# Row projection begun a block ahead, and a reordered prelude, in a one-core graph attention kernel

## The edit

In the main part the rows are prepared two blocks ahead and projected one block ahead, after steps 1 and 2. `qa` lies over `h_pair` and `hT` in place of `x_in` and `h_pair`. In the prelude the merged weights are made in another order, the values are transposed two tiles ahead, the key scale is found for each half of the keys by itself, and key splitting has three buffers and begins at value tile 6. The diff, cut to its core:

```diff
-        qa = kib(178, 8, "p (s n) -> p s n", s=8)
-        qa_cols = kib(178, 4, "p (r g f n) -> p r g f n", r=2, g=2, f=2)
+        qa = kib(182, 8, "p (s n) -> p s n", s=8)
+        qa_cols = kib(182, 4, "p (r g f n) -> p r g f n", r=2, g=2, f=2)
-        KJ = (190, 159)
+        KJ = (190, 159, 45)
+        KEY_TOP = (3, 16)
         def kjob_at(i):
-            return [j for j in range(8) if 9 + (3 * j) // 2 == i]
+            return [((i - 6) // 2, (i - 6) % 2)] if 6 <= i < 22 else []
...
             def load_x(pair):
-                sp.wait_ge(s_qlo, 2 * pair)
+                sp.wait_ge(s_c, pair)
                 sp.dma_start(x_in, x_p[pair]).then_inc(s_x, 16)
...
-                if B < NR - 1:
-                    transpose_h(B + 1)
...
+                if B < NR - 1:
+                    store_q(B + 1)
                 transpose_p(B - 1, 3)
                 store_row(B - 1, 0)
                 load_row(B, 0)
-                if B < NR - 1:
-                    store_q(B + 1)
                 if B < NR - 2:
-                    load_x(B + 2)
+                    transpose_h(B + 2)
+                if B < NR - 3:
+                    load_x(B + 3)
...
             v_transpose(0)
+            v_transpose(1)
             for i in range(V_EARLY):
-                v_transpose(i + 1)
+                v_transpose(i + 2)
                 v_product(i)
-                if i == 5:
+                if i == 4:
                     pe.wait_ge(s_hT, 16)
                     pe.wait_ge(s_alo, DT)
                     for f in range(DT):
                         project(0, f)
...
                     if B < NB:
                         scores(B, step)
-                    if B < NR - 1 and step == 5:
-                        for f in range(2, DT):
-                            project(B + 1, f)
...
-                    if B < NR - 1 and step == 4:
-                        pe.wait_ge(s_hT, 16 * (B + 2))
-                        pe.wait_ge(s_q32, DT * (B + 1))
-                        if B == 0:
-                            pe.wait_ge(s_vlo, V_EARLY)
-                        for f in range(2):
+                    if B < NR - 1 and step in (1, 2):
+                        if step == 1:
+                            pe.wait_ge(s_hT, 16 * (B + 2))
+                            pe.wait_ge(s_q32, DT * (B + 1))
+                            if B == 0:
+                                pe.wait_ge(s_vlo, V_EARLY)
+                        for f in (2 * step - 2, 2 * step - 1):
                             project(B + 1, f)
... (ScalarE, steps of a block)
                     if step == 2:
+                        store_o(B - 2, 1)
                         if job:
-                            relu(B + 1)
-                        store_o(B - 2, 1)
+                            q_out(B + 1, 0)
                     if step == 3:
+                        if job:
+                            q_out(B + 1, 1)
+                            q_hi(B + 1, 0)
                     if step == 4:
+                        if job:
+                            q_hi(B + 1, 1)
                     if step == 5:
-                        if job:
-                            q_out(B + 1, 0)
-                            q_out(B + 1, 1)
                     if step == 6:
-                        if job:
-                            q_hi(B + 1, 0)
                     if step == 7:
-                        if job:
-                            q_hi(B + 1, 1)
+                        if B < NR - 2:
+                            relu(B + 2)
... (VectorE, steps of a block)
                     if step == 1:
-                        if job:
-                            row_scales(B + 1)
                     if step == 2:
-                        if job:
-                            h_lo(B + 1)
                     if step == 3:
                         if job:
-                            h_dots(B + 1)
+                            q_sums(B + 1)
+                            q_lo(B + 1, 0)
                     if step == 4:
+                        if job:
+                            q_lo(B + 1, 1)
                     if step == 5:
                         weights(B - 1)
+                        if B < NR - 2:
+                            row_scales(B + 2)
                     if step == 6:
-                        if job:
-                            q_sums(B + 1)
-                            q_lo(B + 1, 0)
                     if step == 7:
-                        if job:
-                            q_lo(B + 1, 1)
+                        if B < NR - 2:
+                            h_lo(B + 2)
+                            h_dots(B + 2)
```

More of the change, by code:

```diff
@@ L140, in adjacency_attention @@
         sc_q = sb("sc_q", [P, 5])
-        sc_k = sb("sc_k", [P, 5])
-        bound_sq = sb("bound_sq", [P, 2])
+        sc_k = [sb(f"sc_k{i}", [P, 5]) for i in range(2)]
+        bound_sq = sb("bound_sq", [P, 3])
         v_alpha = sb("v_alpha", [P, 1])
         inv_pv = sb("inv_pv", [P, 1])
-        inv_qk = sb("inv_qk", [P, 1])
+        inv_qk = sb("inv_qk", [P, 2])
         q_alpha = sb("q_alpha", [P, 1])
@@ L216, in adjacency_attention @@
         s_vld = [sem(f"s_vld{i}") for i in range(2)]
[L218 to L223, removed]
+        s_kin = [sem(f"s_kin{i}") for i in range(3)]
+        s_kt = [sem(f"s_kt{i}") for i in range(3)]
+        s_ktj = [sem(f"s_ktj{i}") for i in range(3)]
+        s_khi = [sem(f"s_khi{i}") for i in range(3)]
+        s_klo = [sem(f"s_klo{i}") for i in range(3)]
+        s_kT = [sem(f"s_kT{i}") for i in range(3)]
         s_kTa = sem("s_kTa")
@@ L380, in _ @@
             load_key(2)
+            transpose_h(0)
             load_key(3)
-            transpose_h(0)
-            for s in range(4, 8):
-                load_key(s)
+            sp.wait_ge(s_rows_ps, 3)
+            sp.wait_ge(s_asq, DT)
+            load_kjob(kjob_tile(2), 2)
+            load_key(4)
+            load_key(5)
+            load_x(1)
             store_v(0)
[L386 to L389, removed]
             store_q(0)
-            load_x(1)
-            store_v(1)
             for j in range(8):
+                if j == 1:
+                    load_key(6)
                 transpose_kjob(j)
+                if j and j + 2 < 8:
+                    next_kjob(j + 2)
+                if j == 0:
+                    store_v(1)
                 if j == 2:
+                    load_key(7)
                     store_v(2)
@@ L398, in _ @@
                     store_v(3)
+                    for u in range(2):
+                        sp.wait_ge(s_ksq_a, 14 + 2 * u)
+                        sp.wait_ge(s_ksq_d, 14 + 2 * u)
+                        load_adj(0, u)
+                if j == 6:
+                    transpose_h(1)
+                    load_x(2)
             def transpose_p(b, j):
@@ L553, in _ @@
                 last.then_inc(s_c_ps, 1)
[L555 to L559, removed]
             pe.wait_ge(s_csq, DT)
@@ L563, in _ @@
             pe.wait_ge(s_wq, 16)
[L564 to L567, removed]
             pe.wait_ge(s_wk, 16)
[L569 to L576, removed]
             for e in range(DT):
-                if e < 3:
-                    pe.wait_ge(s_rows, (1, 2, 4)[e])
-                else:
+                if e == 3:
                     pe.wait_ge(s_fro, 1)
@@ L586, in _ @@
                 last.then_inc(s_a_ps, 1)
+            pe.wait_ge(s_rep, 3)
             pe.wait_ge(s_clo, DT)
-            pe.wait_ge(s_rows, 5)
+            for f in range(DT):
+                for j in range(DT):
+                    nc.tensor.matmul(bank[6][:, f:f + 1], wk_sb[:, j, f * P:(f + 1) * P], b_cols[:, 0, j:j + 1],
+                                     start=(j == 0), stop=(j == DT - 1))
+            for j in range(DT):
+                last = nc.tensor.matmul(bank[6][:, DT:DT + 1], b_rep[:, 0, j, :], b_cols[:, 1, j:j + 1],
+                                        start=(j == 0), stop=(j == DT - 1))
+            last.then_inc(s_rows_ps, 1)
+            for j in range(DT):
+                last = nc.tensor.matmul(bank[4][:, :], b_rep[:, 1, j, :], wq_sb[:, j, :],
+                                        start=(j == 0), stop=(j == DT - 1))
+            last.then_inc(s_rows_ps, 1)
             pe.wait_ge(s_asq, DT)
+            pe.wait_ge(s_rows, 3)
             nc.tensor.matmul(bank[7][:, 0:2 * DT], ones, sq_sums[:, 1:3, :].rearrange("p i f -> p (i f)"),
@@ L593, in _ @@
             pe.wait_ge(s_vcol, 1)
-            nc.tensor.matmul(bank[4][0:1, 0:P], top_col[:, 0:1], ident, start=True, stop=True).then_inc(s_vcolT, 1)
+            nc.tensor.matmul(bank[6][0:1, 0:P], top_col[:, 0:1], ident, start=True, stop=True).then_inc(s_vcolT, 1)
+            pe.wait_ge(s_bm, 16)
+            for i in range(DT):
+                nc.tensor.matmul(bank[5][:, :], b_rep[:, 2, i, :], wmT[:, i, :], start=(i == 0), stop=False)
```

(152 more changed lines are left out.)

181 lines of the change are left out of this document (86 added, 95 removed).

## The computation

```python
h = relu(layernorm(x))                        # (4096, 512)
q = h @ Wq.T + bq                             # (4096, 512)
k = key @ Wk.T + bk                           # (4096, 512)
v = value @ Wv.T + bv                         # (4096, 512)
scores = q @ k.T / 64 * adj                   # (4096, 4096)
scores = where(abs(scores) < 1e-5, -1e9, scores)
out = x + (softmax(scores) @ v) @ Wm.T + bm
```

## Where the time went without the edit

| | |
|---|---|
| median of 3 runs | 1667.38 us (1658.52 to 1667.54) |
| profiled execution | 1665.99 us, span 1664.2 us |
| TensorE (PE) busy | 1524.6 us, 92% |
| VectorE (DVE) busy | 1147.1 us, 69% |
| ScalarE (ACT) busy | 687.4 us, 41% |
| share of the chain that ended last | PE 54%, DVE 20%, issue 4%, DMA 3%, ACT 2% |

### One profiled run, no edit

The page is one execution under the profiler, slowest core; times in us unless marked ns, Lnnn a source line. Parts: engine busy times, 40 slices in busy tenths (PEclk is TensorE's granted clock), DMA queues, the critical chain, the costliest instruction groups (busy, mean ns, idle before and its releaser), DMA issues.

```text
span 1664.2 us, 19239 instructions
## 1 busy us (share of the span) xinstructions
PE 1524.6 (92%) x7190; PEld 723.4 (43%) x7190; DVE 1147.1 (69%) x1939; ACT 687.4 (41%) x868; POOL 122.0 (7%) x103
## 2 busy tenths in 40 slices
PE   8676797899998998999899999999999999999998
PEld 4342353344444444444444444344444444444443
DVE  2854477766768767768666765677777777777775
ACT  2453344444444445444444433333443433334332
POOL 0102200100101001010100100000100001011000
PEclk9888899999999999999999999999999999999999
DMA  9378617656575665767647589856666666676655
GB/s 357 88 247 178 138 38 181 149 132 154 138 190 147 162 163 133 171 160 190 157 126 163 139 252 275 244 161 174 168 162 170 178 183 180 172 179 173 167 135 114
DMA packets 425392, 282.31 MB, mean 170 GB/s; under 512 B 363601, under 2 KB 363601, under 8 KB 425042
## 3 DMA queue, kind: packets, MB, share of 16 engines
q1 hardware_dynamic: 425298, 281.07, 64.5%
HBM read 147.86 MB, written 42.99 MB: 115 GB/s over the span
## 4 chain that ended last, share of the span: by engine, by line
PE 54%; DVE 20%; issue 4%; DMA 3%; ACT 2%; SPq 1%; DVEq 0%; ACTq 0%
PE bank L653 26%; PE bank L711 24%; PE bank L626 4%; DVE arena L1243 3%; DVE arena L1216 2%; DVE arena L1228 2%; DMA arena<-arena 2%; DVE arena L1225 2%; DVE arena L1130 2%; DVE arena L1201 1%; ACT arena L800 1%; DVE bn L1084 1%; DVE arena L1193 1%; ACT arena L896 1%; DMA arena<-k_scr 1%
## 5 line engine op out<-in xcount | busy, mean ns | idle before, releaser
L711 PE MATMUL bank<-arena 128*128 128x512 f16 x3072 | 707.5, 380 | 8.5 <-DMA arena<-arena 8.4
L653 PE MATMUL bank<-arena 128*128 128x512 f16 x2688 | 647.1, 389 | 67.5 <-DVE arena L1130 53.6
L711 PEld LDWEIGHTS bank<-arena 128*128 128x128 f16 x3072 | 302.0, 98 | 375.0 <-DMA arena<-arena 10.9
L653 PEld LDWEIGHTS bank<-arena 128*128 128x128 f16 x2688 | 265.0, 100 | 403.7 <-DVE arena L1130 61.0
L874 ACT ACTIVATE arena<-arena 128x1024 f32<-128x1024 f32 x128 | 134.8, 1053 | 403.9 <-DVE arena L1216 403.9
L882 ACT ACTIVATE arena<-arena,neg_max 128x2048 f32<-128x2048 f32 x64 | 128.2, 2002 | 164.6 <-DVE neg_max L1235 164.6
L1216 DVE SCALAR_TENSOR_TENSOR arena<-arena,c_all 128x1024 f32<-128x1024 f32 x128 | 167.6, 1310 | 19.9 <-DVE arena L1201 3.7
L1228 DVE CUSTOM_DVE_ANT_0 arena<-arena 128x1024 f32<-128x1024 f32 x128 | 158.9, 1242 | 19.2 <-DVE arena L1225 1.0
L1189 DVE SCALAR_TENSOR_TENSOR arena<-bank,inv_qk,arena 128x512 f32<-128x512 f32 x64 | 48.0, 751 | 173.6 <-PE bank L653 173.6
L1243 DVE SCALAR_TENSOR_TENSOR arena<-arena 128x1024 f16<-128x1024 f32 x128 | 156.6, 1223 | 6.0 <-ACT arena L896 4.2
L619 PE MATMUL bank<-arena 128*128 128x512 f16 x384 | 104.6, 430 | 44.6 <-DVE arena L1054 40.2
(11 more groups left out here) (163 smaller groups left out, 890.4 us busy)
## 6 DMA issues: line engine op xcount, KB each, us to landing
arena<-in_adj_dram SPq DMA_DIRECT2D x64, 1024.0 KB, 6.0
q_scr<-arena SPq DMA_DIRECT2D x16, 896.0 KB, 4.5
arena<-q_scr SPq DMA_DIRECT2D x16, 896.0 KB, 5.5
arena<-in_L_gnn_value_dram SPq DMA_DIRECT2D x8, 1024.0 KB, 14.3
arena<-in_x_dram SPq DMA_DIRECT2D x16, 512.0 KB, 5.5
arena<-in_L_gnn_key_dram SPq DMA_DIRECT2D x8, 1024.0 KB, 6.8
arena<-in_L_gnn_key_dram SPq DMA_DIRECT2D x32, 256.0 KB, 3.0
o_scr<-arena SPq DMA_DIRECT2D x32, 256.0 KB, 2.8
```

Of the source, the lines that this page charges most:

```text
L653: ins = nc.tensor.matmul(bank[target][:, :], q7[b % 2][:, hq, qo, f * P:(f + 1) * P], k7[u][:, :, ko, hk, f, :], start=(first and i == 0), ...
L711: last = nc.tensor.matmul(bank[O_BANK + r][:, :], pT[j % 2][:, hp, q % 2 * 4 + k, :], v16[:, t, hv, :], start=(t == 0 and i == 0), stop=(t ...
```

## Measured

New time over old: 0.9341, so faster.

The kernel after took 1555.73 us, the median of 4 runs (1554.57 to 1557.76), against 1666.68 us before: a ratio of 0.9341, with a 95% interval of 0.9312 to 0.937. The change saved 111 us.

The account below looks back on a forecast made before the run. TensorE was taken as the bound, busy 631 of 640 us in the main part's second half but waiting in the first half and prelude. 1667 - 65 (main part) - 33 (prelude) = 1569 us, range 1540 to 1606 us.

Parts of the forecast that it names:

- The wait and the slow restart: Start of 15 main-part blocks: TensorE's 3.65 us wait for the split and 1.4 us slower matmuls go, saving 75 us.
- The 10 us taken back for new short waits: Main part: row scales in step 5 and transposition due before step 1 cost 10 us, leaving 65 us gain.
- The prelude, 33 us: Prelude: transposing two tiles ahead hides the low-part round trip; 33 us saved, about half of two losses.
- The other side: Projection before step 2 waits 7.3 us for late rows; 15 blocks lose 55 us, 1722 us; slower by over 1%: 0.03.

## Review

### Why the prediction was right, and which of its terms were off

**The main cause.** In both kernels the rows of a block are projected during the block before it. The change moves that from steps 4 and 5 to steps 1 and 2, and the split that VectorE makes of the projected rows from steps 6 and 7 to steps 3 and 4. Before, TensorE stood still at the start of 15 blocks until this split was done: 53.6 us, with 28.5 us more for matmuls at a lower granted clock, mostly behind these pauses. The earlier place took both away. With the main part changed alone the kernel took 1577.62 us, 88 of the 111 us saved, and no such wait was left; with projection and split put back late, and rows still prepared two blocks ahead, the wait came back with 59.3 us and the kernel took 1656.41 us. So it is the place of the projection and split that pays; rows ready early are only what allows it, since the projection reads them.

Why the pause was 3.6 us long is seen in VectorE's timeline of the kernel before, at the end of a block (start us, us, what):

```profile
302.51 0.75 DVE L1201 SCALAR_TENSOR_TENSOR arena<-bank,inv_qk,arena 128x512 f32<-128x512 f32 x1
303.40 1.28 DVE L1216 SCALAR_TENSOR_TENSOR arena<-arena,c_all 128x1024 f32<-128x1024 f32 x1
304.60 1.22 DVE L1130 TENSOR_TENSOR arena<-arena 128x1024 f16<-128x1024 f32 x1
```

The second part of the split, L1130, stood last in the block's order, behind a mask, the last sum (L1201) and the product with the adjacency (L1216). TensorE's last matmuls of the block ended at 302.2 us, and it went on at 305.87, as soon as the split was done. VectorE was not short of time: it was busy 71% of blocks 1 to 15 (531 of 745 us). The split came late because it was made in the last step of a block for the first step of the next. Whether moving the split alone forward within VectorE's last step would have been enough was not tried.

**The wait and the slow restart, 15 times 5.0 us, 75 us: the mechanism was right, the restart was taken too small.** The wait of 53.6 us is gone. The score products' own busy time fell as well, though they are the same 2688 matmuls; their group in the page of the kernel before and after (busy us, mean ns, idle before):

```profile
L653 PE MATMUL bank<-arena 128*128 128x512 f16 x2688 | 647.1, 389 | 67.5 <-DVE arena L1130 53.6
```

```profile
L672 PE MATMUL bank<-arena 128*128 128x512 f16 x2688 | 624.5, 380 | 3.9 <-DMA arena<-k_scr 3.3
```

The 22.6 us between 647.1 and 624.5 are score products alone. Over blocks 1 to 15 all matmuls together were busy 28.5 us less (680.6 and 652.1 us, the same 3349 matmuls, at a granted clock of 0.96 before and 1.00 after), which is 1.9 us a block where 1.4 was forecast. The forecast read its 1.4 us from a single block, in which twelve matmuls took 4.11 us in place of 2.75. That it lay so near was luck: behind the 14 pauses of 3.65 us in the kernel before, twelve matmuls took between 2.76 and 5.30 us, 4.25 on average, and in most blocks the next twelve were a little slow too.

That it is the clock was shown by filling the pause of the kernel before with 14 useless matmuls in each of 14 blocks: the score products started no sooner, but the twelve matmuls behind the pause took 2.76 us in all 14 blocks, and the kernel went from 1665.56 to 1651.12 us. The granted clock was 1.00 in such twelve matmuls and 0.50 in twelve that followed an unfilled pause of 3.64 us, with the projection put back late. Those twelve began 5.10 us before the matmuls behind them, 0.425 us each; in unbroken work that is 2.59 us, 0.216 us each. The Trainium skill, page "TensorE: Matmul & The Clock Gate", section "Part 1: The HAM clock gate", says that "the default state is throttled, and activity releases the throttle", and lists two states of this gate, 1.2 and 2.4 GHz. The traces agree with two levels, 0.50 and 1.00, and with times per matmul that differ by a factor of two.

**The 10 us taken back for new short waits: this term was too large.** The forecast feared that the row scales in step 5 and the transposition of the rows would make TensorE wait anew. In the kernel after, the projection waited 1.1 us once and a score product 0.5 us once, 1.6 us in all. VectorE's busy time is the same, and its split now lies where TensorE has other matmuls to run.

**Small waits for VectorE were left out of the sum.** Before, 13 waits for the last sum (L1201) and one each for two others cost 8.5 + 2.1 + 1.1 = 11.7 us; they went too. With them and all the slow matmuls the main part's sum is 53.6 + 28.5 + 11.7 - 1.6 = 92 us, as measured over blocks 0 to 15 (4.1 + 88.4 us), where the forecast had 65.

**The prelude, 33 us: too high, and for the wrong reason.** The new prelude gave 19.8 us in the traces and 15 us when it was changed alone (1650.32 us, with an interval of 11 to 22 us). The forecast put it down to values transposed two tiles ahead, which should hide the round trip over ScalarE and VectorE. With one tile ahead and all else kept, the kernel took 1558.78 us against 1555.73: the second tile is worth about 3 us, and the two sets of runs overlap. The step that failed was to read the wait for the low part of a value tile as the latency of that round trip. In the longest pauses VectorE and ScalarE, each in its fixed order, were held at key work that came before the value tile. The trace of the kernel before shows this already at the longest of the 13 waits (start us, us, what, and in the bracket idle time and what ended it):

```profile
167.59 1.15 ACT L794 ACTIVATE arena<-arena,sc_k 128x1024 f16<-128x1024 f32 x1 [7.36 <-POOL arena L527]
...
168.77 1.28 DVE L1075 SCALAR_TENSOR_TENSOR arena<-arena,sc_k 128x1024 f16<-128x1024 f32 x1 [7.32 <-ACT arena L794]
...
171.99 0.74 DVE L1054 SCALAR_TENSOR_TENSOR arena<-bank,sc_val,arena 128x512 f16<-128x512 f32 x1
...
172.79 5.04 PE L619 MATMUL bank<-arena 128*128 128x512 f16 x12 [7.32 <-DVE arena L1054]
```

ScalarE waited for keys that GpSimd prepares, VectorE for ScalarE, and the low part of the value tile (L1054) came only after VectorE's key work. The second longest wait, 6.67 us, has the same form; the other eleven, 26 us, were not followed. The timeline of the kernel after shows one such pause of TensorE from its source on (all engines; SPq is the queue that issues transfers):

```profile
116.56 8.43 SPq L349 DMA_TRANSPOSE arena<-arena  x1
...
125.04 1.05 SPq L334 DMA_DIRECT2D arena<-in_L_gnn_key_dram  x2
...
129.43 0.73 POOL L540 TENSOR_TENSOR arena<-arena 128x256 f32<-128x256 f32 x1 [45.81 <-DMA arena<-in_L_gnn_key_dram]
...
132.35 1.15 ACT L813 ACTIVATE arena<-arena,sc_k 128x1024 f16<-128x1024 f32 x1 [7.20 <-POOL arena L545]
...
133.53 1.29 DVE L1069 SCALAR_TENSOR_TENSOR arena<-arena,sc_k 128x1024 f16<-128x1024 f32 x1 [8.29 <-ACT arena L813]
...
135.54 1.11 PE L622 MATMUL bank<-arena 128*128 128x128 f32 x4 [7.93 <-DVE arena L1048]
```

A load of keys went out only when a transposing transfer ahead of it had left the queue after 8.43 us. GpSimd then waited for the keys, ScalarE 7.20 us for GpSimd, VectorE 8.29 us for ScalarE, and the split of the next value tile stood behind VectorE's key work, so TensorE waited 7.93 us. A value tile more in advance does not help against that. That the transposing transfer sets the time is read from this one pause and was not tested. What of the 15 to 20 us came from the earlier start of the value products (59.92 against 65.45 us, 5.5 us), from the key scale by halves, from the third key buffer and from the earlier key jobs was not separated.

**The other side** of the forecast, a projection that waits 7.3 us a block for rows that come late, did not come: TensorE was busy 646 of 649 us in those blocks. At 43.8 us a block the main part is now TensorE's own work.

**The total came nearer than its parts.** The main part gave 27 us more than forecast (92 against 65) and the prelude 13 us less (20 against 33), so that the sum, 1569 us against 1555.73 measured, missed by 13 us. That the two errors partly cancelled was luck.

### What to carry to other kernels

When an engine with time to spare is waited for, look at where in its order the awaited instruction stands: work that is made in the last step of an iteration for the first step of the next wants to be moved a part of an iteration earlier, together with what it needs, and the buffers that this costs. Count a pause of TensorE twice, once as idle time and once as slower matmuls behind it: in blocks 1 to 15 idle time fell by 59.8 us and the busy time of the same matmuls by 28.5 us. Read the second part from several pauses, since it differed here from 0 to 2.5 us for twelve matmuls behind pauses of one length. A wait that names a short operation is not yet the latency of that operation; follow the chain back to the first engine that stood still before pricing a longer lead.

### What the runs showed of the hardware that was not expected

Useless matmuls in a pause made this kernel faster: 14 of them in each of 14 pauses of the kernel before saved 14 us, though they add 44.6 us of TensorE work.

Pauses of one length do not all cost the same: behind 14 pauses of 3.65 us in the kernel before, twelve matmuls took 5.30 us six times, 4.1 to 4.2 us four times and 2.76 us, no slower than in unbroken work, four times. Why they differ was not found.

A transposing transfer kept its queue to itself while it was issued. Three of them took up the queue for 4.26, 8.43 and 5.48 us, at 110.64, 116.56 and 126.19 us of the kernel after, against 0.4 to 0.6 us for each of the plain loads and stores around them, and loads behind them went out only when they had ended.
